# New units for the key, context and value jobs of the next batches in a gated cross-attention kernel

## The edit

Three tables of unit numbers change; a number of 24 or more lies in the batch after. No instruction is added or removed.

```diff
-    KEY_STEPS = {0: (11, 14, 18), 1: (9, 13, 17)}
-    VALUE_STEPS = {1: (2, 5, 24), 2: (11, 15, 24)}
+    KEY_STEPS = {0: (11, 17, 23), 1: (11, 17, 23)}
+    VALUE_STEPS = {1: (0, 5, 29), 2: (11, 17, 29)}
...
-    CTX_STEPS = (6, 9, 12)
+    CTX_STEPS = (6, 12, 18)
```

## The program it belongs to

```python
x = x + tanh(g_xattn[0]) * xattn(layernorm(x), ctx, ctx, Wq, bq, Wk, bk, Wv, bv, Wo, bo)
x = x + tanh(g_ffn[0]) * moe(layernorm(x), Wg, bg, W1, b1, W2, b2)
# xattn: x (32, 56, 128), ctx (32, 1500, 96); 16 heads of 8
q = query @ Wq + bq;  k = ctx @ Wk + bk;  v = ctx @ Wv + bv
attn = softmax(q k^T * 8**-0.5)           # over 1500 keys
out = (attn v) @ Wo + bo
# moe: 8 experts, hidden 512, gelu, the two largest gates are kept and normalised
```

## The kernel as it stood

| what | before |
|---|---|
| time, median of 3 runs | 136.06 us (135.93 to 136.19) |
| the profiled execution's own time | 135.95 us |
| its span, slowest core | 134.2 us (all cores 133.0 to 134.2 us) |
| TensorE matmuls busy | 127.1 us (95%) |
| VectorE / ScalarE / GpSimd busy | 83.9 / 82.4 / 55.7 us |
| TensorE's share of the chain that ended last | 89% |
| granted TensorE clock | 1.0 on all cores |
| exponentials, 96, mean | 553 ns |
| reductions of the row maxima, 84, mean | 673 ns |

### Profiler output for the unedited kernel

The page is one execution under the profiler, slowest core; times in us unless marked ns, Lnnn a source line. Parts: engine busy times, 40 slices in busy tenths (PEclk is TensorE's granted clock), DMA queues, the critical chain, the costliest instruction groups (busy, mean ns, idle before and its releaser), DMA issues.

```text
span 134.2 us, 3770 instructions; the slowest of 8 cores (133.0 to 134.2 us)
## 1 busy us (share of the span) xinstructions
PE 127.1 (95%) x1498; PEld 109.8 (82%) x1498; DVE 83.9 (63%) x189; ACT 82.4 (61%) x173; POOL 55.7 (42%) x74
## 2 busy tenths in 40 slices
PE   6879999999999999999999999999999999999980
PEld 3238869887888888888989898889998999999980
DVE  5645995987866639577378597465633365595440
ACT  3375455968759689787578486595574970368000
POOL 5249979878959815999800020022000002400000
PEclk9999999999999999999999999999999999999999
DMA  3985499999980999201999999960000000000000
GB/s 112 185 233 131 107 176 224 229 227 231 223 192 19 200 222 205 64 5 30 199 231 205 226 250 277 319 219 1 5 0 5 0 0 5 0 20 0 0 0 22
DMA packets 5344, 16.77 MB, mean 125 GB/s; under 512 B 1231, under 2 KB 2476, under 8 KB 5326
## 3 DMA queue, kind: packets, MB, share of 16 engines
q1 hardware_dynamic: 5038, 16.25, 52.1%
q10 hardware_dynamic: 288, 0.27, 0.6%
HBM read 7.15 MB, written 0.11 MB: 54 GB/s over the span
## 4 chain that ended last, share of the span: by engine, by line
PE 89%; DVE 6%; issue 1%; POOL 1%; POOLq 0%
PE scores_ps L1091 16%; PE prep_ps L1034 16%; PE pv_ps L1104 15%; PE prep_ps L1190 11%; PE prep_ps L1174 6%; PE scores_ps L1174 5%; PE misc_ps L1055 5%; PE misc_ps L1044 2%; PE scores_ps L1055 2%; DVE keys L902 2%; PE scores_ps L1007 2%; DVE part_max L755 1%; PE pv_ps L1055 1%; PE misc_ps L1013 1%; PE misc_ps L1016 1%
## 5 line engine op out<-in xcount | busy, mean ns | idle before, releaser
L755 DVE TENSOR_REDUCE part_max<-prep_ps 128x1 f32<-128x500 f32 x84 | 52.6, 673 | 20.6 <-PE prep_ps L1034 20.2
L704 ACT ACTIVATE prob_all<-scores_ps 125x448 f32<-125x448 f32 x96 | 46.3, 553 | 11.0 <-PE scores_ps L1091 10.7
L1091 PE MATMUL scores_ps<-q_quad,keys 97*125 97x224 f32 x192 | 36.6, 281 | 0.2
L1034 PE MATMUL prep_ps<-key_h,q_h 128*128 128x500 f32 x84 | 35.6, 433 | 0.7 <-DVE q_h L917 0.4
L1091 PEld LDWEIGHTS scores_ps<-q_quad,keys 97*125 97x125 f32 x192 | 32.3, 187 | 4.3 <-issue 1.2
L1104 PE MATMUL pv_ps<-prob_all,val_gelu 125*17 125x112 f32 x768 | 21.5, 260 | 0.0
L1034 PEld LDWEIGHTS prep_ps<-key_h,q_h 128*128 128x128 f32 x84 | 15.7, 191 | 4.2 <-issue 1.9
L1104 PEld LDWEIGHTS pv_ps<-prob_all,val_gelu 125*17 125x17 f32 x768 | 17.5, 97 | 1.8
L539 POOL TENSOR_TENSOR key_l<-key_full,key_h 128x500 fp32r<-128x500 f32 x12 | 15.1, 1258 | 1.7 <-ACT key_full L631 1.0
L476 POOL TENSOR_TENSOR var_eps<-mean_var,ln_eps_c 112x1 f32<-112x1 f32 (+1 forms) x3 | 0.6, 192 | 33.7 <-DVE mean_var L745 33.7
L527 POOL TENSOR_TENSOR key_h<-key_full,zero 128x500 fp32r<-128x500 f32 x9 | 9.2, 1021 | 2.9 <-ACT key_full L631 2.9
(11 more groups left out here) (121 smaller groups left out, 163.6 us busy)
## 6 DMA issues: line engine op xcount, KB each, us to landing
keys<-key_h SPq DMA_DIRECT2D x28, 187.5 KB, 4.3
w<-W_dram SPq DMA_DIRECT2D x8, 512.0 KB, 10.6
keys<-key_l SPq DMA_DIRECT2D x14, 187.5 KB, 4.4
ctx_gelu<-ctxT_dram SPq DMA_DIRECT2D x3, 562.5 KB, 7.2
ctx_gelu<-ctxT_dram SPq DMA_DIRECT2D x3, 187.5 KB, 4.2
keys<-key_h SPq DMA_DIRECT2D x4, 125.0 KB, 2.3
keys<-key_h SPq DMA_DIRECT2D x4, 62.5 KB, 2.7
keys<-key_l SPq DMA_DIRECT2D x2, 125.0 KB, 2.3
```

Of the source, the lines that this page charges most:

```text
L704: nc.scalar.activation(prob_of(u), scores_ps[0:KP, u % BANKS, 0:HALF], ACT.Exp, scale=SCALE).then_inc(exp_done, 1)
L755: nc.vector.reduce_max(part_max[:, m, g:g + 1], max_bank(b, i)[:, 0:CK], AX_X).then_inc(max_reduced, 1)
L1034: mm(max_bank(b, i)[:, 0:CK], q_h[b % 2][:].rearrange("p h q -> p (h q)")[:, m * P:(m + 1) * P], key_h[b % 2][:, GT * g:GT * g + GT], star ...
L1091: last = mm(scores_ps[0:KP, u % BANKS, (g % 2) * QN:(g % 2 + 1) * QN], keys[0:KS, b % 2, g, t], q_quad[b % 2][0:KS, g], start=True, stop=True)
```

## A guess before measuring

TensorE was taken to bound the main loop, busy 95% of the span, so only its waits could move. Terms of -0.9 and +0.7 gave -0.2 us, of which half was taken: 135.95 us, range 135.4 to 136.5.

## Timing with the edit

The edit cost 1.9% of the run time.

The changed kernel takes 138.67 us (median of 4 runs, 138.54 to 138.93) against 136.12 us for the kernel before (median of 4: the three runs known so far and one more, 137.18 us): a ratio of 1.0191, 95% interval 1.0146 to 1.0235. It is slower by 2.55 us.

A forecast was written before the change was run, and what follows sets the result against it.

The forecast's parts named there:

- Batch 2, value group from unit 0 to unit 5: Ahead of the block needing it: copy ends 1.68 us after first matmul, TensorE's other work some 1.2; 0.3 us on.
- Batch 3, the third value group likewise: Start of batch 3: ScalarE no longer stands behind a value group, 0.1 us off.
- Batch 1, value group from unit 2 to unit 0: Group holds ScalarE; next five exponentials end after TensorE is ready for the block at unit 6: 0.4 us on.
- Key groups: Key group at unit 23 fills TensorE's waits: about 0.5 us off in batch 0, 0.3 at batch 1's end.
- The way to slower that was named: Batch 3's last key group delays GpSimd's heads past TensorE's first maximum: adding 0.7 us gives 136.6; slower overall 0.27.

## Review

### Why the prediction was wrong

The forecast was 135.95 us, a hair faster; measured was 138.67 us, 2.55 us more than before. The main cause: the third value group of batches 2 and 3 went from unit 0 to unit 5, where it waits for a PSUM bank in which another job's result still lies for VectorE, and then the block of weighted values waits for ScalarE's copy of the group. With that group alone put back, two stretches fell by 2.03 us together (6.33 to 5.08 and 5.85 to 5.07 us), and the ratio to the kernel before was 1.0042 instead of 1.0191. (A batch has 24 units, each a set of scores and their exponentials. A block is the 48 matmuls that weigh the values of six units, and a stretch is the time from the start of one block to that of the next. A value group is eight matmul records and ScalarE's copy of what they make.)

- *Batch 2, value group from unit 0 to unit 5: 0.3 us more was forecast, 1.24 us came.* This is the step that failed. It counted the group's own length up to the end of its copy (1.68 us against some 1.2 us of other work, less 0.2) and took the bank as free. The transposes of unit 3 stood in it: TensorE was idle for 0.70 us until VectorE, behind three maxima, had made the heads from them. In a run that moved the transposes behind the value group (to unit 8, those of the heads to unit 10, with the key groups at their old units) the stretch was 5.16 us instead of 6.34: 0.82 us less, beyond the transposes' own 0.36. The copy's part was there too, but the smaller one, 0.28 us of idle time ahead of the block: the other work was 1.59 us (69.24 to 71.11 without that wait) and not 1.2, for which no row was given.
- *Batch 3, the third value group likewise: 0.1 us less was forecast, 0.78 us more came.* The same step, and here neither the bank nor the copy was counted at all. ScalarE did become free earlier (the exponentials begin 2.02 us after the block's start, before 3.18), but the value group now stood behind the logits in the bank (0.43 us of idle time), and the block behind the copy (0.52 us). The group put back took the loss away; its two parts are read from the trace, as no run parts them here.
- *Batch 2, value group from unit 15 to 17: nothing was forecast, 0.77 us came.* With all value groups at their old units the stretch was 5.25 us, with only the third one put back it stayed at 6.00. By the trace the wait is for VectorE, which does a residual there besides its maxima (0.36 us idle before one maximum is the largest piece); that reason is read from the trace and was not isolated by a run.
- *Batch 1, value group from unit 2 to unit 0: 0.4 us more was forecast, 0.49 came.* The cause was right: the exponentials start later, since ScalarE waits for the value group and copies it first. The place was not: TensorE was to wait at the block of unit 6, but by the trace it waits inside the stretch, for a bank of scores that ScalarE has not emptied yet (1.16 us where 0.67 was enough). So that the size came out near is in part luck.
- *Key groups: 0.8 us less was forecast for the ends of batches 0 and 1; 0.41 us is what they brought.* The two waits there went away, 0.57 and 0.34 us. But three other stretches, where a key group had stood between the maxima and now stands behind them, became 0.15, 0.19 and 0.16 us longer (for the last one 5.55 less the 0.68 us that left it, against 5.03). There six maxima follow each other at TensorE's pace of 0.45 us, and VectorE takes 0.62 us for each (1.85 us for three). This term was left out. That VectorE is the reason is read from the trace; no run isolates it, and the context roundings moved together with the key groups. With the value groups put back the kernel measured 0.9957 of the time before (0.9923 to 0.9992).
- *The way to slower that was named*, the heads of batch 3 late on GpSimd, did not bind: their first half was done at 68.62 us, and the first maximum that needs them began at 70.13, held up by the value group ahead of it. With the key groups and context roundings put back, and the value groups new, the ratio stayed at 1.0203.

All four lost stretches together are 3.28 us, the keys' gain 0.41 us: 2.87 us, against 2.86 us between the first and the last block. The two profiled executions, 138.79 and 135.95 us, differ by 2.84 us as well. The medians of four runs differ by 2.55 us, and the interval of their ratio reaches from 2.0 to 3.2 us.

The Trainium skill, Perfetto Trace Analysis, section Optimizing Tensor Performance (Matmuls), advises that independent matmul groups rotate through different PSUM banks, so that reading one out overlaps the next group's matmuls. The trace shows what it costs where they do not: here groups that have nothing to do with each other share one bank, and TensorE stood idle for 0.70 us until VectorE had read it out. No run gave them two banks. The Trainium skill, PSUM — Partial Sum Buffer, section Engine vs sequencer instructions, says that matmuls start and complete in program order; the trace agrees, since the maximum behind the waiting value group, whose heads were there at 68.62 us, began only after it, at 70.13 us.

### What to carry to other kernels

A job that is moved in an in-order stream takes with it its inputs, its readers and the buffer that it writes. Before moving it, list what was last put into that buffer ahead of the new place, who reads it, and how far behind that engine is; a copy placed right ahead of its user is waited for. A group of matmuls between other work may be what gives a slower engine time to catch up: where one engine produces at 0.45 us and the next consumes at 0.62 us through three buffers, the work in between is worth its place (here, by the trace, 0.15 to 0.19 us in a stretch).

### What was not expected of the hardware

Nothing here is a new behaviour of the chip. What surprised is how exactly the stretches repeat: on another core and in another kernel with the same order of work they agree within 0.05 us (5.79, 4.56 and 4.97 us for the last three, within 0.01, in every kernel), so that 0.15 us in one stretch can be read where the ratios of whole runs have intervals of 0.35 to 0.67% to either side, which is 0.5 to 0.9 us.
